# Placing a frame sooner in the last round, and sharing the first row loads of each experts stage between two DMA queues

**Profile.** The page is one execution under the profiler, slowest core; times in us unless marked ns, Lnnn a source line. Parts: engine busy times, 40 slices in busy tenths (PEclk is TensorE's granted clock), DMA queues, the critical chain, the costliest instruction groups (busy, mean ns, idle before and its releaser), DMA issues.

```text
span 1205.2 us, 25061 instructions
## 1 busy us (share of the span) xinstructions
PE 985.2 (82%) x7868; PEld 710.6 (59%) x7868; DVE 826.1 (69%) x2032; ACT 558.7 (46%) x2140; POOL 546.2 (45%) x715
## 2 busy tenths in 40 slices
PE   2699999999866994799999989999999988387750
PEld 1466676666545884455555556676666765276640
DVE  4678898889543654588788878898889865143334
ACT  0256555555632331366666545655655565132210
POOL 0324564555542002655443232364555544367772
PEclk9699999999987998799999989999999999699985
DMA  8212232211003553100000011232221100133315
GB/s 238 88 51 81 85 112 87 67 41 52 28 19 81 143 150 89 31 21 24 24 19 13 19 44 45 82 112 85 89 75 50 58 20 24 54 93 95 96 48 174
DMA packets 98733, 84.60 MB, mean 70 GB/s; under 512 B 18408, under 2 KB 81525, under 8 KB 98608
## 3 DMA queue, kind: packets, MB, share of 16 engines
q1 hardware_dynamic: 70224, 56.42, 15.5%
q0 software_dynamic: 9216, 17.34, 4.6%
q10 hardware_dynamic: 19168, 9.25, 2.8%
HBM read 39.22 MB, written 24.91 MB: 53 GB/s over the span
## 4 chain that ended last, share of the span: by engine, by line
PE 48%; POOL 14%; issue 14%; DVE 12%; SPq 5%; ACT 4%; DMA 3%; POOLq 0%; DVEq 0%
PE ps L909 8%; PE ps L868 7%; PE ps L926 7%; PE ps L798 6%; POOL answers L1814 4%; PE ps L832 4%; POOL swapped L1738 4%; PE ps L1013 3%; PE ps L820 3%; PE ps L860 3%; ACT prob L1503 3%; DVE shift L1191 3%; POOL shared L1666 2%; DVE xn L1118 2%; PE ps L1030 2%
## 5 line engine op out<-in xcount | busy, mean ns | idle before, releaser
L1503 ACT ACTIVATE prob<-ps,shift 128x128 f32<-128x128 f32 (+1 forms) x768 | 311.9, 421 | 109.5 <-DVE shift L1191 108.7
L1191 DVE TENSOR_REDUCE shift<-ps 128x4 f32<-128x512 f32 (+1 forms) x192 | 182.3, 950 | 36.4 <-PE ps L868 24.8
L909 PE MATMUL ps<-tb,prob 128*128 128x128 f32 x1152 | 169.1, 283 | 0.0
L909 PEld LDWEIGHTS ps<-tb,prob 128*128 128x128 f32 x1152 | 124.9, 142 | 61.9 <-issue 55.4
L1503 ACT ACTIVATION_READ_ACCUMULATOR prob<-ps,shift 128x1 f32 x768 | 158.5, 206 | 0.0
L1196 DVE COPY pT<-ps 128x512 f32<-128x512 f32 x192 | 131.4, 684 | 32.6 <-PE ps L909 32.5
L1729 POOL DMA_INDIRECT routed<-row_out,row_at x128 | 128.9, 1007 | 28.2 <-issue 23.8
L1532 ACT ACTIVATE yraw<-ps 128x256 f32<-128x256 f32 x128 | 49.0, 383 | 156.8 <-PE ps L926 156.5
L926 PE MATMUL ps<-pT,v 128*64 128x256 f32 x768 | 112.2, 398 | 11.6 <-issue 8.6
L868 PE MATMUL ps<-keyT,qT 64*128 64x256 f32 (+1 forms) x1024 | 121.0, 356 | 0.0
L1814 POOL DMA_INDIRECT answers<-yraw,qT x96 | 94.4, 983 | 51.4 <-issue 28.0
(11 more groups left out here) (166 smaller groups left out, 1736.6 us busy)
## 6 DMA issues: line engine op xcount, KB each, us to landing
swapped<-rot_b SPq DMA_DIRECT2D x160, 128.0 KB, 2.1
qT<-routed SPq DMA_DIRECT2D x192, 68.0 KB, 1.9
shared<-in_w_up SPq DMA_DIRECT2D x32, 256.0 KB, 3.2
by_block<-yraw ACTq DMA_DIRECT2D x24, 256.0 KB, 2.3
shared<-in_w_down SPq DMA_DIRECT2D x32, 128.0 KB, 2.9
shared<-answers SPq DMA_DIRECT2D x8, 512.0 KB, 7.2
routed<-nothing ACTq DMA_DIRECT2D x1, 2244.0 KB, 10.3
routed<-row_out,row_at POOLq DMA_INDIRECT x128, 2.4
```

What stands on the lines that cost most here:

```text
L909: last = pe.transpose(ps[:, BANK_SIDE + bank, h * P:(h + 1) * P], prob[:, s % 4, h, c * P:(c + 1) * P], ident)
L1191: dve.tensor_reduce(shift[:, lt % 2, 4 * g:4 * g + 4], score_view(L, s, lt), AX.X, ALU.max, negate=True)\
L1503: last = act.activation(prob[:, s % 4, h, 0:keys(lt)], score_view(L, s, lt)[:, h, :], ACT.Exp, bias=shift[:, lt % 2, one:one + 1], accum_o ...
```

**Old kernel.**

| what | value |
|---|---|
| measured, median of 3 | 1206.99 us |
| the profiled execution | 1207.14 us, span 1205.2 us |
| busy: PE, DVE, ACT, POOL | 985.2, 826.1, 558.7, 546.2 us |
| first experts stage, us 382 to 466 (84 us): PE busy, POOL busy | 79.87, 0.00 us |
| second experts stage, us 1058 to 1183 (125 us): PE busy, POOL busy | 85.42, 93.40 us |
| granted PE clock, us 366 to 382 and 382 to 466 | 0.58 and 1.00 |
| granted PE clock, us 1041 to 1058 and 1058 to 1183 | 0.68 and 0.91 |
| row loads, L749, 192 in all | 68 KB each, median 1.9 us from issue to landing |
| scatter of answers, L1814, 96 in all | mean 983 ns on POOL |
| last four sends of the first feed-forward layer | start at 360.81, 362.18, 363.44, 364.70 us; the last lands 2.28 us after its start |
| block offsets ready (end of L1387) | 364.40 us and 1037.10 us |
| last send landed | 366.98 us and 1041.15 us |

**Task.**

```python
# inside the feed-forward block
x = x + (y @ proj_w + proj_b)                       # y: output of the windowed attention, 16 heads
h2 = _rmsnorm(x, ffn_norm_w).reshape(Bx * Tx, Dx)
glogits = h2 @ gate_w + gate_b                      # 32 experts
topv, topi = jax.lax.top_k(glogits, TOPK)           # 4 of them per token
gw = jax.nn.softmax(topv, axis=-1)
combine = jnp.zeros((N, E), x.dtype).at[jnp.arange(N)[:, None], topi].add(gw)
def body(acc, we):
    wu, wd, ce = we
    ug = h2 @ wu
    u, g = (ug[:, :DFF], ug[:, DFF:])
    return (acc + ce[:, None] * (jax.nn.silu(g) * u @ wd), None)
...
x = x + 0.5 * ffn(layernorm(x)); x = x + attn(layernorm(x)); x = x + 0.5 * ffn(layernorm(x))
```

**Change tried.** The place of a tile in the last round goes into the frame of its pick, one frame sooner, and the sends with it. Of the groups 0 and 1 of each experts stage, SP issues two row loads of four, and ScalarE reads the offsets and issues the other two, after the same waits.

```diff
     def place_slot(self, k):
 
-        return 13 if k == ROUNDS - 1 else 14
+        return 12 if k == ROUNDS - 1 else 14
...
                     for b, at in enumerate(rows):
+                        if g < 2 and b > 1:
+                            continue
                         sp.dma_start(rows_in[:, g % XSLOTS, b, :], routed[bass.ds(at, P), :])\
                             .then_inc(S[f"x_loaded{g % XSLOTS}"], 16)
...
+                act.wait_ge(pads_zero, 16)
+                act.wait_ge(*S.at("plan_step", 4))
+                L = layers[2 * number]
+                halves = [nc.values_load_multi_w_load_instructions(
+                    block_rows[0:1, GROUP * g:GROUP * (g + 1)], engines=(mybir.EngineType.Activation,), min_val=0,
+                    max_val=XROWS - P)[1][2:] for g in range(2)]
+                for n in range(4):
+                    act.wait_ge(*L.signals.at(f"sent{n}", BATCH * 32))
+                for g in range(2):
+                    for b, at in enumerate(halves[g]):
+                        act.dma_start(rows_in[:, g, b + 2, :], routed[bass.ds(at, P), :]).then_inc(S[f"x_loaded{g}"], 16)
+
                 copy_x(0)
                 copy_x(1)
                 silu(0)
```

**Estimate beforehand.** SP's issue of row loads was taken to set the pace at each experts stage's head. Two stages at 2.2 us give 4.4 us, placing 0: 1206.99 - 4.4 = 1202.6 us, range 1200.6 to 1205.2 us.

**Outcome.** New time over old: 0.997, so close to no change.

The changed kernel takes 0.997 times the time of the kernel before, 95% interval 0.9961 to 0.9979, from 22 runs of each: medians of 1205.78 us against 1208.33 us. By the ratio it is 3.6 us faster (0.003 x 1208.33), between 2.5 and 4.7 us. The kernel before had a median of 1206.99 us in the three runs that the prediction started from; the ratio on that base gives 1203.4 us. That is inside the stated range of 1200.6 to 1205.2 us; the raw median of 1205.78 us lies 0.6 us above it, as the range was laid on the lower base. The profiled execution took 1204.32 us, with a span of 1202.5 us.

What follows compares the result with a forecast made beforehand.

Steps and rivals of the forecast that it cites:

- 2.2 us per stage: Head of each experts stage: SP leaves out four load issues, so group 1 is complete about 2.2 us sooner.
- group 0 complete 1.1 us sooner: Head of each experts stage: SP leaves out two issues of group 0, so it is complete about 1.1 us sooner.
- Both stages are shifted whole: Both experts stages: all later work moves with the head, nothing outside fixes their ends, 2 x 2.2 = 4.4 us gained.
- Sooner placing brings nothing: Last round's place and sends a frame sooner: counted as 0, half a microsecond either way for reassigned PSUM banks.
- The predicted side effect: Sends of the last round: one older send is queued behind the new ones, where POOL has slack; no size given.
- the slow clock: Head of each stage, 0.58 and 0.68 granted: lasts until the same moment, so more products run slow; no separate size.
- the strongest way to the other side: Slow clock at stage heads plus late ScalarE offset reads, with POOL blocked behind a place: about 1207.5 us.
- The other fear: First experts stage: the offset reads on ScalarE come late; no separate size.

**Why the prediction was right, and what it mis-sized.**

**The main cause: at the head of each experts stage PE waits for what SP's queue still has to issue, and the change takes four issues of 0.54 us out of it.** In the second stage PE turned group 1 4.87 us behind SP's first row load, 6.94 us before. The prediction summed this to 2.2 us per stage and 4.4 us in all. With the loads shared and the placing left as it was the kernel measured 5.2 us faster (ratio 0.9957, 0.9942 to 0.9972), with the sharing in the first stage alone 2.4 us (0.9980), in the second alone 2.8 us (0.9977), each of the two to within 1.8 us. The full change measured 3.6 us (0.997, 0.9961 to 0.9979). The predicted 4.4 us are inside the intervals of both the full change and the sharing alone.

**The issues count, and not the transfers.** From SP's first row load to PE's turning of group 1 the second stage took 6.87 to 7.05 us with eight loads on SP (6.94 us before), 5.88 us when SP issued six, and 4.87 to 4.98 us when it issued four: 0.5 us per issue. In the kernel with six, group 1 was loaded by SP alone and was sooner all the same. With all eight on SP but the second set of offsets read ahead it took 5.59 us, so that 1.35 us of offset reads weigh as much as two and a half issues. The Trainium skill, page "DMA: Bandwidth & Descriptors", section "Issuing engines are not separate DMA queues", says that starting DMAs on several engines "will only save the time on the sequencer it takes to initiate the DMA, which is usually small relative to the DMA itself". The trace agrees with the first half for group 1, since the time saved is that of the issues taken away. One issue is small here too, 0.54 us against the 1.9 us that a load takes to land; four of them in a row ahead of the last load are 2.2 us.

**Group 0 gained half of what was predicted.** The prediction had group 0 complete 1.1 us sooner, for two issues fewer. From SP's first load to the turning of group 0 the second stage took 3.44 us before and 2.89 us after, 0.55 us less: PE turned the group 1.83 us behind the last of its four issues before, and 2.34 us behind SP's last of two after. Why the loads land later behind their issue when two queues start them isn't shown. It cost nothing, as the up products wait for group 1, and that came 2.07 us sooner. In both stages the second turning now follows the first by 1.98 us. In the first stage it waits for ScalarE's copy of group 0; in the second stage of the kernel with the sharing alone this copy ends at 1046.54 us and the last load lands at 1046.58 us. So the loads hardly hold PE back any longer there.

**"Both stages are shifted whole" held in the second stage.** There POOL's scatters follow each other with 0.30 us between them, and from the first to the last they take 122.4 or 122.5 us in each of the eight profiled executions, one of each kernel. The first was 2.84 us and the last 2.81 us sooner after the change. Not all of that is the sharing: in this execution SP's first load came 2.53 us behind the start of the last send, in the other seven 3.95 to 4.17 us. From that first load to the first scatter it took 16.95 us after and 19.39 us before; with the sharing alone 17.50 us. So the head gave 1.9 to 2.4 us. The rest of the 2.84 us is the early landing less a later start of the sends; neither half of the change alone showed such a landing, and why it came isn't shown.

**The first stage's gain was hidden in the profile, not lost.** The profile after showed a first stage as long as before (100.10 against 100.18 us). I first took that for a gain given back, and expected 0 to 1.2 us of the sharing in this stage alone; it measured 2.4 us, and though the interval of 0.6 to 4.2 us doesn't rule that reading out by itself, the traces speak against it. The granted clock had fallen from 1.00 to 0.50 for some 3.4 us, shortly after PE had waited 1.89 us for DVE's spot reduction, and the same fall came in a kernel whose first stage was unchanged (102.77 us). It costs 1.66 us: from the turning of group 7 to that of group 9 it takes 10.76 to 10.78 us with the fall and 9.11 us without it. Another 0.74 us was a wait for the row loads of group 6, one of whose issues took 1.37 us instead of 0.33 us; with the first stage unchanged that wait was up to 1.95 us. With equal clock the sharing shortens the stage by 2.3 to 2.4 us (97.73 against 100.07 and 100.18 us) and by 2.7 to 2.8 us (99.96 and 100.10 against 102.77 us). What decides in which execution the clock falls is left open; all these kernels have the wait.

**Sooner placing brings nothing, as predicted.** Alone it measured 1.0003 (0.9989 to 1.0016), and the last send started as far behind the last row maximum as before, to 0.01 us in both layers. The predicted side effect came as said: an older send is queued behind the new ones, and POOL waits for a place that it didn't wait for before. Timeline of the changed kernel, POOL, last round of the first layer:

```profile
323.07 1.03 POOL L1743 DMA_INDIRECT routed<-row_out,row_at  x1 [0.19 <-issue]
324.93 0.23 POOL L1740 TENSOR_TENSOR earlier<-earlier,picked 128x32 bf16<-128x32 bf16 x1 [0.83 <-DVE row_at L1283]
```

POOL's last send of that batch starts at 330.41 us where it was 328.82 us, 0.8 us of it from a later start of the whole layer, and POOL is then idle for some 7 us, so that it costs nothing. Whether the placing costs something beside the sharing isn't shown: 3.6 us (2.5 to 4.7) with it and 5.2 us (3.4 to 7.0) without it overlap. So that 3.6 us came out near the predicted 4.4 us may owe something to luck.

**Besides group 0, the slow clock was mis-sized.** The prediction spoke of it only at the head of a stage, as the strongest way to the other side, and put it at nothing in its sum. The fall in the middle of the first stage costs 1.66 us when it comes, and isn't shown to come from the change. A small part did come as feared at the head: in the second stage of the kernel with the sharing alone, the turning of group 2 still ran at the slow clock, which it had not done before, and came 4.29 us behind that of group 1 where it was 3.94 us. Timeline of that kernel, then of the one before:

```profile
1050.98 1.06 PE L1005 MATMUL ps<-tb,qT 128*128 128x128 f32 x4
```

```profile
1052.28 0.60 PE L1003 MATMUL ps<-tb,qT 128*128 128x128 f32 x4
```

So 0.35 us of the 2.06 us won at group 1 were given back there; the full change's own execution kept them (3.95 us). The other fear, that ScalarE's offset reads come too late in the first stage, was nearly empty: its first load started 0.25 us after SP's there, and 0.03 us after in the second.

**What to carry to other kernels.**

At the start of a stage that waits for several small loads, count the issues and register reads that one queue must execute ahead of the last load that counts; here an issue was 0.54 us and a set of four offsets 1.35 us, of which the load from SBUF was only 0.30 us, against 1.9 us for a row load to land. Give half of them to a queue whose engine is idle, or read offsets while the data is still on its way, and check that the reads end before it lands. Judge such a change by the same stretch in several executions: one fall of the clock (1.66 us) and one slow issue (up to 1.6 us more than usual) together were as large as the gain that was looked for.

**What was not expected of the hardware.**

- A wait of PE of 1.9 us amid dense work was followed by some 3.4 us at half the granted clock in three of the eight traces, and not in the other five, which had the same wait. It cost 1.66 us each time, read between the same two turnings.
- Three or four issues of row loads in each first stage took 0.75 to 1.90 us instead of 0.33 us, among them in all eight traces one of group 6. In the kernel before one of the first four was hit too (1.14 us), so that the 7.79 us of its first head are some 0.8 us above the 6.88 and 6.95 us of the two other kernels whose first stage had all its loads and reads on SP in the old order. The cause is open.
- The last send landed either about 2.3 or about 3.8 us after its start. In the first stage SP's first load followed the start of the last send by 2.54 or 2.55 us in seven of eight traces; in the second it was 3.95 to 4.17 us in seven and 2.53 us in one. The first stage of the eighth trace, with 3.14 us, is the one in which SP still read offsets.
